# A graph attention layer with layer norm: one row block in half tiles, the last block's x added by TensorE, one-hots in two operations, fewer row gathers in flight

**Profiler page.** The page is one execution under the profiler, slowest core; times in us unless marked ns, Lnnn a source line. Parts: engine busy times, 40 slices in busy tenths (PEclk is TensorE's granted clock), DMA queues, the critical chain, the costliest instruction groups (busy, mean ns, idle before and its releaser), DMA issues.

```text
span 300.2 us, 5511 instructions
## 1 busy us (share of the span) xinstructions
PE 268.1 (89%) x1858; PEld 156.2 (52%) x1858; DVE 218.2 (73%) x351; ACT 198.0 (66%) x267; POOL 84.8 (28%) x95
## 2 busy tenths in 40 slices
PE   8793789988899999999998999999998707999994
PEld 3592438333445455455453445444443204999993
DVE  1799697999599999998767888999798600053175
ACT  2499477999999998886889787986987630000001
POOL 6602377776236567000000000273000072000000
PEclk9855556999999999999999999999999977999999
DMA  6000699986233455200000000010000064000111
GB/s 174 0 2 27 180 331 354 330 313 196 64 103 97 141 158 162 76 2 0 0 2 0 0 2 0 0 46 27 1 0 2 0 183 142 26 11 28 35 37 35
DMA packets 13942, 24.68 MB, mean 82 GB/s; under 512 B 1760, under 2 KB 8288, under 8 KB 13920
## 3 DMA queue, kind: packets, MB, share of 16 engines
q0 software_dynamic: 5632, 18.88, 18.7%
q1 hardware_dynamic: 8288, 5.50, 6.4%
HBM read 21.23 MB, written 3.15 MB: 81 GB/s over the span
## 4 chain that ended last, share of the span: by engine, by line
PE 66%; DVE 12%; ACT 5%; issue 3%; POOL 2%; DMA 2%; POOLq 0%; ACTq 0%; DVEq 0%; SPq 0%
PE ps L543 24%; PE ps L612 9%; PE ps L574 9%; PE ps L614 5%; PE ps L568 4%; DVE A L217 4%; PE ps L537 2%; PE ps L554 2%; POOL d_b L352 2%; PE ps L465 2%; ACT stage L771 2%; DVE stage L1087 1%; PE ps L373 1%; PE ps L511 1%; PE ps L491 1%
## 5 line engine op out<-in xcount | busy, mean ns | idle before, releaser
L543 PE MATMUL ps<-A,D 128*128 x372 | 86.7, 380 | 1.4 <-issue 1.0
L543 PEld LDWEIGHTS ps<-A,D 128*128 x372 | 36.1, 97 | 42.1 <-issue 10.8
L352 POOL DMA_INDIRECT d_b<-crow,ranku x16 | 17.5, 1091 | 111.9 <-DVE crow L1105 73.1
L1087 DVE SCALAR_TENSOR_TENSOR stage<-ps,stage 128x1024 f32<-128x1024 f32 (+1 forms) x34 | 39.4, 1157 | 13.3 <-ACT stage L783 13.3
L771 ACT ACTIVATE stage<-ps 128x1024 f32<-128x1024 f32 (+1 forms) x34 | 33.0, 969 | 20.1 <-PE ps L554 20.0
L331 POOL DMA_INDIRECT A<-adjT,perm x31 | 34.0, 1097 | 33.3 <-DVE A L217 19.4
L612 PE MATMUL ps<-D,A 128*128 128x256 f16 x256 | 42.4, 273 | 0.7 <-DMA D<-d_b 0.7
L1091 DVE SCALAR_TENSOR_TENSOR stage<-rrow,cfloor,stage 128x1024 f32<-128x1024 f32 (+1 forms) x34 | 41.6, 1222 | 1.3
L614 PE MATMUL ps<-D,A 128*128 128x128 f16 x256 | 42.3, 219 | 0.0
L217 DVE SCALAR_TENSOR_TENSOR A<-A,ecol 128x1024 f16<-128x1024 f32 x31 | 39.1, 1294 | 0.5
L574 PE MATMUL ps<-stage,xws 128*128 128x512 f32 x76 | 37.3, 608 | 1.3 <-DVE stage L1091 1.3
(11 more groups left out here) (219 smaller groups left out, 395.4 us busy)
## 6 DMA issues: line engine op xcount, KB each, us to landing
tmp<-xT SPq DMA_DIRECT2D x4, 256.0 KB, 3.9
d_xw<-stage SPq DMA_DIRECT2D x1, 1024.0 KB, 5.1
D<-d_b SPq DMA_DIRECT2D x4, 256.0 KB, 3.8
out<-crow SPq DMA_DIRECT2D x3, 256.0 KB, 2.3
A<-adjT,perm POOLq DMA_INDIRECT x31, 5.9
xws<-d_xw,perm POOLq DMA_INDIRECT x16, 3.6
d_b<-crow,ranku POOLq DMA_INDIRECT x16, 2.7
out<-crow SPq DMA_DIRECT2D x1, 128.0 KB, 1.8
```

The source lines that it names most:

```text
L352: nc.gpsimd.indirect_dma_start(out=d_b, out_offset=bass.IndirectOffsetOnAxis(ap=ranku[:, b:b + 1], axis=0), in_=Bn[:, b, :, :].rearrange(" ...
L543: nc.tensor.matmul(num[bank + c], D[:, d, bass.ds(slot, 1), :], A[:, h, bass.ds(k, 1), a, c * W:(c + 1) * W], start=False, stop=False, ski ...
L1087: V.scalar_tensor_tensor(L, num_of(t), 1.0 / 256, L, ALU.mult, ALU.mult).then_inc(S["num_read"], 1)
```

**Timings so far.**

| what | value |
|---|---|
| median of 3 runs | 303.28 us (302.31 to 304.19) |
| profiled execution | 301.96 us, span 300.2 us |
| TensorE busy | 268.1 us (89%) |
| VectorE busy | 218.2 us (73%) |
| ScalarE busy | 198.0 us (66%) |
| GpSimd busy | 84.8 us (28%) |
| chain that ended last, by engine | TensorE 66%, VectorE 12%, ScalarE 5%, issue 3%, GpSimd 2%, DMA 2% |
| att step of VectorE, L1087, 128x1024 fp32 | 1157 ns in the mean, x34 |
| scatter of B, L352 | 1091 ns in the mean, x16 |
| turning B, L580, four fp32 128x128 from 240.78 us on | 0.66 us |

**Reference program.**

```
XW    = x @ W                                   # x (2048, 128), W (128, 128)
Z     = leaky_relu(s_row[:, None] + s_col[None, :], 0.01)   # s_col = XW a[:128], s_row = XW a[128:]
den   = exp(Z)
num   = adj @ den                               # adj (2048, 2048), fp32
att   = where(num != 0, den / num, 0)
H     = adj @ (att @ XW)
out   = layernorm(x + H)                        # over the 128 features, eps 1e-5
```

**Change tried.**

- `HALVED` is 15 and not 14: row block 14 of the second half is one item of 1024 columns, and block 15 alone is done in two items of 512. There are 33 items and not 34. VectorE's copy `bt_back(2)`, which stands ahead of the last item's att, then waits for the product of the item right before it.
- In the last product, x of block 15 is added in PSUM by a matmul with the identity; B's high and low halves go to the same 128 columns of PSUM, in three matmuls of 128 columns where there were one of 256 and one of 128. VectorE reads its statistics and its norm from PSUM, and its two additions for that block are gone.
- The one-hots of the columns' places are made in two operations over eight blocks each, not in sixteen.
- A gather of the first half waits until the third before it has landed. In the second half, two gathers and not six are issued ahead of the low parts; four gathers of XW come early, the others two ahead.

```diff
-AHEAD = 6
+AHEAD = 2
+FLIGHT = 3
-HALVED = NB - 2
+HALVED = NB - 1
 LAST = 2 * NB + NB - HALVED
 ITEMS = ([(t // NB, t % NB, 0, 2) for t in range(NB + HALVED)]
          + [(1, J, c, 1) for c in range(2) for J in range(HALVED, NB)])
...
         def in_halves(t):
 
-            return NB <= t < FULL - 1
+            return NB <= t < FULL - 2
...
             def fetch(n):
                 h, b = divmod(n, NB)
+                if FLIGHT <= n < NB:
+                    pool.wait_ge(S[f"g{n - FLIGHT}"], 16)
...
-            for b in range(NB):
-                if b == NB - 1:
-                    pool.wait_ge(S["slots_ready"], 1)
-                if b >= AHEAD:
-                    wait_lo(pool, NB + b - AHEAD)
-                fetch(NB + b)
+
+            def fetch_xw(b):
                 nc.gpsimd.indirect_dma_start(
                     out=xws[:, b * FEAT:(b + 1) * FEAT], out_offset=None, in_=d_xw,
                     in_offset=bass.IndirectOffsetOnAxis(ap=perm[:, 1, 2, b:b + 1], axis=0)).then_inc(S[f"xws_in{b // XG}"], 16)
 
+            for b in range(AHEAD):
+                fetch(NB + b)
+            for b in range(XG):
+                fetch_xw(b)
+            for b in range(AHEAD, NB):
+                if b == NB - 1:
+                    pool.wait_ge(S["slots_ready"], 1)
+                wait_lo(pool, NB + b - AHEAD)
+                fetch(NB + b)
+                if b + 2 < NB:
+                    fetch_xw(b + 2)
...
                 for b in range(NB):
-                    if i == 0 and b >= AHOT:
+                    if i:
+                        pe.wait_ge(S["hots_c"], 1 + b // (NB // 2))
+                    elif b >= AHOT:
...
             def add_h(i, k):
 
                 c, o = i // 4, i % 4 * P
+                if i == NB - 1:
+                    to = h_block(i)[:, 0:P]
+                    if k == 0:
+                        nc.tensor.matmul(to, ident[:, :], xs[:, i * P:(i + 1) * P], start=True, stop=False, skip_group_check=True)
+                    for d, a in ((0, 0), (1, 0), (0, 1)):
+                        mm = nc.tensor.matmul(to, A[:, c // 2, k, a, c % 2 * W + o:c % 2 * W + o + P], B16[:, k, d, :],
+                                              start=False, stop=(k == NB - 1 and a == 1), skip_group_check=True)
+                    return mm
...
-                for b in range(NB if i else AHOT):
+                if i:
+                    for b in (0, NB // 2):
+                        n = NB // 2
+                        V.tensor_tensor(lowhot[:, b:b + n, :], place[:, 1, b:b + n].unsqueeze(2).to_broadcast([P, n, P]),
+                                        ramp16[:, 0:P].unsqueeze(1).to_broadcast([P, n, P]), ALU.is_equal).then_inc(S["hots_c"], 1)
+                    return
+                for b in range(AHOT):
...
-                link(V.tensor_tensor(y[:, b0:b0 + n, :], xs[:, b0 * P:(b0 + n) * P].rearrange("p (b f) -> p b f", f=FEAT),
+                if b0 == NB - 1:
+                    rows = [h_block(b0)[:, 0:P]]
+                else:
+                    rows = [y[:, b, :] for b in blocks]
+                    link(V.tensor_tensor(y[:, b0:b0 + n, :], xs[:, b0 * P:(b0 + n) * P].rearrange("p (b f) -> p b f", f=FEAT),
                                      h_sums(b0, n, 0), ALU.add))
-                link(V.tensor_tensor(y[:, b0:b0 + n, :], y[:, b0:b0 + n, :], h_sums(b0, n, 1), ALU.add))
+                    link(V.tensor_tensor(y[:, b0:b0 + n, :], y[:, b0:b0 + n, :], h_sums(b0, n, 1), ALU.add))
                 for b in blocks:
-                    i = V.bn_stats(stats[:, b, :], y[:, b, :])
+                    i = V.bn_stats(stats[:, b, :], rows[b - b0])
...
-                    i = V.tensor_scalar(y[:, b, :], y[:, b, :], mv[:, b, 0:1], rstd[:, b:b + 1], ALU.subtract, ALU.mult)
+                    i = V.tensor_scalar(y[:, b, :], rows[b - b0], mv[:, b, 0:1], rstd[:, b:b + 1], ALU.subtract, ALU.mult)
```

More of the change, by code:

```diff
@@ L200, in graph_attention_layernorm @@
         names = """b_late warm_sb p_rst rst_sb slot_hot p_slot in_w in_x0 in_x1 in_x2 in_x3 in_ws in_c p_wa wa_sb p_row p_col r_even r_odd rcol_sb ccol_sb p_xw xw_sb xw_out
-            const ramp flags flags_used flags_sum own vals_r vals_c pv where low_places far hots_act tot tot_sb upto cmp_lohi p_lohi cmp_slots p_slots hots p_place perm_r perm_c rs_ready cs_ready thr hot p_pre top p_top rowtop cmax crow_t crow_sb
+            const ramp flags flags_used flags_sum own vals_r vals_c pv where low_places far hots_act hots_c tot tot_sb upto cmp_lohi p_lohi cmp_slots p_slots hots p_place perm_r perm_c rs_ready cs_ready thr hot p_pre top p_top rowtop cmax crow_t crow_sb
             slots_ready mask_ready hi_done hi_late hi_dve lo_dve e_zero e_hi e_ready p_sums sums_hi sums_sb
@@ L430, in place_sorted @@
                     else:
-                        pe.wait_ge(S["hots"], (AHOT if i else 0) + b + 1)
+                        pe.wait_ge(S["hots"], b + 1)
                     mm = nc.tensor.matmul(bt[1][:, 0:5 * NB], lowhot[:, b, :], moved[:, b, :, :].rearrange("p v h -> p (v h)"),
@@ L623, in _ @@
                             pe.wait_ge(S["var"], 1)
+                            pe.wait_ge(S["x_in"], 16)
                         for k in range(k0, k0 + (4 if b0 == 0 else NB)):
```

**Estimate beforehand.** Four stretches were each taken as bound by something else, the loop over items almost all by TensorE. 303.28 - 0.2 (one-hots) + 0.3 (gathers) - 0.5 (end of items) - 0.4 (last block) = about 302.5 us, range 300.9 to 304.3 us.

**Effect.** The kernel now needs 1.5% more time.

The changed kernel takes 307.29 us (median, 305.86 to 308.65), the kernel before 302.38 us (301.84 to 304.19): ratio 1.0152, 95% interval 1.0123 to 1.018. It is 4.9 us slower. The profiled execution took 307.12 us with a span of 305.4 us, 5.2 us above that of before.

The account below looks back on a forecast made before the run.

Parts of the forecast that it names:

- Three in flight: First half's gathers: three in flight keep near the pace of the transfers, with VectorE behind them; no loss counted.
- Two ahead in the second half: Second half's gathers: a few casts wait by some tenths to 1 us; 0.3 us lost.
- the right cast: Second half: the cast at 103.71 us, whose gather, released at 99.95 us, lands at 104.1 us.
- the buffer: Second half: TensorE has a buffer of an item against late casts, so only 0.3 us is lost.
- One-hots in two operations: Places of the columns: two VectorE operations of about 1.2 us replace sixteen taking 2.72 us; 0.2 us off.
- End of the items: Loop's end: one item less brings the product ahead of VectorE's copy, which leads to B's first scatter, earlier; 0.5 us off.
- Last block: Last block: two additions go, an identity matmul of about 0.2 us and slower PSUM reads come in; 0.4 us off.
- the strongest way to the other side: Gathers two ahead land 1 to 2 us late at several casts, outgrowing TensorE's buffer: 306 us; over 1% slower had chance 0.08.

**Why the prediction was wrong.**

The prediction said 302.5 us, no change to speak of, in a range up to 304.3 us; it became 307.3 us. It started from 303.28 us for the kernel before, which took 302.38 us over ten runs, so it forecast 0.8 us less and 4.9 us more came. Most of the miss lies in one sentence: that three gathers in flight "keep the first half near the pace of the transfers, and VectorE is behind them there". In what follows, item 0 is the first item of the loop, counted from the first gather of adj.

- Three in flight, taken as free, is the main cause. With this wait put into the kernel before and nothing else, it took 306.97 us against 302.47 us, 4.5 us more (four runs, 2.5 to 6.7 us); with it taken out of the changed kernel, that fell from 307.29 us to 304.05 us. The arithmetic was there to be done from the trace before: a gather took 4.1 us at the least from issue to landing, 5.0 us in the middle between 50 and 140 us and 6.0 us in the first half, so three in flight give one in 1.7 to 2 us. Unrestrained, sixteen were issued from 33.93 to 55.88 us, one in 1.46 us, and 6.0 / 1.46 makes 4.1 in flight on average. After the change it was one in 1.99 us (34.46 to 64.31 us). With five allowed in flight the kernel took 302.4 us against 302.62 us, as fast as without a limit. Of the 4.83 us by which the tenth gather came later after the first, 3.2 us are waits for landings and 1.6 us longer issues. The Trainium skill, "DMA: Bandwidth & Descriptors", section "Anatomy of one DMA — SWDGE (gpsimd) path", says that the fixed part of a DMA's time is mostly the wait for the receipt of its last write and not its setup. No row here parts the two; what the traces show is that landing shrank only from 6.0 to 5.5 us when fewer gathers were in flight, so that most of it stayed.
- The wrong engine was looked at. VectorE's low parts do come behind the gathers, but ScalarE casts the first ten gathers one by one ahead of its work on den, after which the loop starts, and it had 0.41 us to spare on that way. The tenth cast ended at 58.85 us and not 54.06 us. When only the gathers from the eleventh on were held to three in flight, the tenth was no later than with no wait and the kernel took 304.31 us against 304.05 us, so that 3.0 us of the loss hang on the first ten. The late gathers were not shown to be free: the sixteenth was 3.8 us later there and ScalarE waited 0.95 us for the fifteenth, which did not show in the time, as with no wait ScalarE had waited 1.55 us for TensorE at item 0.
- Two ahead in the second half: the prediction named the right cast and the right 4.1 us, and counted 0.3 us lost, as TensorE's buffer of an item would take the rest. Alone in the kernel before it cost 1.3 us (303.96 against 302.62 us); with the first half's gathers free in the changed kernel, two ahead took 304.05 us and six ahead 302.08 us. In the kernel before with two ahead alone, three casts waited 0.89 to 0.96 us each, 2.77 us in all, on a VectorE that had been 96% busy between 100 and 130 us in the kernel before, and items 0 to 11 took 1.44 us longer. In the changed kernel itself they took 0.96 us longer. The waits were foreseen; the step that failed is the buffer: 1.44 of the 2.77 us came through, about half, so that the term was too small by 1 us.
- One-hots in two operations: 0.2 us off was predicted, with the operations taken as VectorE's affair. They took 2.35 us and not 2.72 us, and the columns' places were ready 10.98 us after the first gather and not 11.35 us. But the issue of a gather beside them took 1.97 us and not 0.94 us. With all gathers as before, which leaves the one-hots as the only change ahead of the loop, the tenth gather was issued 1.0 us later (13.67 against 12.67 us after the first), the tenth cast ended 1.2 us later, and item 0 came 0.8 us later (44.12 against 43.32 us), which is the 1.2 us less the 0.41 us to spare. The way over the places was shorter and no longer the one that ended last: the sign was wrong. The Trainium skill, "SBUF — State Buffer", section "SBUF: two separate sides", calls the port pair that VectorE and GpSimd share an exclusive lock, which a VectorE operation with two inputs in SBUF holds against a GpSimd operation that reads SBUF, for the whole instruction. The traces fit that in part: an issue took 2.01 us beside the long two-input operation just ahead of the one-hots, 1.97 us beside the two-input one-hots and 0.94 us beside the sixteen one-input ones; but from 54.64 us on the kernel before issued gathers in 0.94 us beside an unbroken row of VectorE's low parts, which have two inputs too. So the delay is shown, and this mechanism is only the likely one.
- End of the items: 0.5 us was predicted, all of it ahead of VectorE's copy. From ScalarE's first step of item 29 (the last that all kernels here have in full width) to the first late scatter of B it took 16.55 us in all four traces with the change and 17.10 to 17.12 us in the four without. Of these 0.55 us, 0.32 us lie ahead of the copy and 0.23 us behind it, so the size was right in part by luck. The other 0.4 us of the table's -0.92 lie between items 11 and 29, where nothing was changed; this stretch varies from 86.37 to 86.86 us over the eight traces.
- Last block: 0.4 us was predicted; 44.51 us became 44.26 us, 0.25 us, the same in all traces with and without the change to 0.02 us. The two additions are gone, but the product ended 0.32 us later and not 0.2 us, and the norm that reads PSUM took 0.41 us and not 0.35 us. Right in sign, 0.15 us too large.

With all gathers as before, the other three parts left 302.08 us against 302.47 us, ratio 0.998 (0.9949 to 1.001): no difference that is sure, as the one-hots give back what the ends gain. The outcome was on the side that the prediction called the strongest way to the other side, late gathers, but its 306 us rested on the second half, which alone makes 1.3 us; that it came near 307.3 us is luck.

**What to carry to other kernels.**

A limit on transfers in flight is free only where landing time divided by the limit is below the pace of the issues and of the consumer; count in flight what the trace has now (landing over pace, here 6.0 / 1.46 = 4.1), and stay above that (five cost nothing here, three did, four was not tried). Then ask every engine that waits for the transfers, not only the one with the most work on them: here ten casts of ScalarE ahead of its other work set the start of a loop 23 us later. The chain that ended last does not name an engine that is 0.41 us behind it, so look for the least wait on the others too. And fewer, longer VectorE operations are no gain if GpSimd's issues beside them grow longer: here one grew by 1.0 us for 0.37 us won.

**What the runs showed of the hardware that was not expected.**

TensorE's granted clock fell to 0.50, the lower of its two levels (1.2 of 2.4 GHz), at the loop's start in some traces and not in others. Stretches of the changed kernel (window, us, busy time and number of instructions of PE, PEld, DVE, ACT and POOL, granted clock, DMA share, GB/s):

```profile
78.00:80.00 2.00, 1.35 (x5) 0.53 (x6) 0.99 (x2) 1.97 (x7) 0.00 (x0) 0.88 0.00 0
80.00:82.00 2.00, 2.00 (x7) 0.89 (x6) 1.27 (x2) 1.73 (x3) 0.00 (x0) 0.50 0.00 0
82.00:84.00 2.00, 2.00 (x11) 1.10 (x10) 1.37 (x2) 1.35 (x2) 0.33 (x1) 0.77 0.00 0
```

TensorE had waited 2.28 us ahead of its work for item 0, and its six matmuls there took 2.46 us and not 1.47 us. The fall came in four of eight traces: the changed kernel, the same with the first half's gathers free, the same with the first ten free, and the kernel before with five gathers in flight (where TensorE had waited 1.53 us). It did not come in the kernel before, nor with three in flight alone (which had waited 2.28 us too), nor with all gathers as before (2.25 us), nor with two ahead alone. So no single part of the change brings it for certain, and one trace of each kernel can't say how often it comes. Its cost shows as ScalarE's wait for TensorE at item 0: 0.88 us in the changed kernel and with five in flight, 1.55 us with the first half free, none with the first ten free, where ScalarE was late itself. This may be why two ahead cost 2.0 us with the first half's gathers free (304.05 against 302.08 us) and 1.3 us alone in the kernel before; what sets it off stays open.
